# Moving one more tile of a scaling from GpSimd to ScalarE in a two-layer attention and expert kernel, with another split of a shift and another place for routing

### What is the reference?

```python
def _combine(left, right, W):              # left = right shifted by d tokens
    q, k = left, right                     # as (B, T, 4 lanes, 32)
    v = (left + right) @ W
    att = softmax(einsum('btld,btmd->btlm', q, k) * 32 ** -0.5)
    z = einsum('btlm,btmd->btld', att, v)
    z = z * rsqrt(mean(z * z, -1) + 1e-8) / (1, 2, 3, 4)[lane]
    return left + z

# experts: top 2 of 8 by softmax(x @ gate_w.T + gate_b)
h = relu(einsum('nd,edh->neh', x, w1) + b1)
y = einsum('ne,neo->no', dense_gate, einsum('neh,eho->neo', h, w2) + b2)
```

### Which lines change?

ScalarE scales two of the four tiles of `z` in each slot, in eight instructions, and GpSimd the other two, still in one. At the third level (d = 4) the shift within a tile goes as two transfers of 112 and 12 rows instead of one of 124; the semaphore counts follow. VectorE's second routing moves from between slots 2, 3 and 4 to a point inside them, after the softmax's shift and ahead of the sum of squares, and ScalarE's exponential for it comes one slot earlier.

```diff
-        SCALED = 1
+        SCALED = 2
...
+        def left_parts(level):
+
+            return 16 * (1 + 2 * (level + 1) + (level >= 2))
...
-                if d == 1:
-                    sp.dma_start(left_tok[d:P - 15, b], state_ext[0:P - 16, b, 1:TB + 1]).then_inc(s(f"ld_left{b}"), 16)
-                    sp.dma_start(left_tok[P - 15:P, b], state_ext[P - 16:P - 1, b, 1:TB + 1]).then_inc(s(f"ld_left{b}"), 16)
+                if d in (1, 4):
+                    sp.dma_start(left_tok[d:d + 112, b], state_ext[0:112, b, 1:TB + 1]).then_inc(s(f"ld_left{b}"), 16)
+                    sp.dma_start(left_tok[d + 112:P, b], state_ext[112:P - d, b, 1:TB + 1]).then_inc(s(f"ld_left{b}"), 16)
...
-                slot(n + 2, (n + 2) % B, up=divmod(n + 1, B), down=divmod(n, B), then=(lambda: router_exp(1)) if n == 1 else None)
+                slot(n + 2, (n + 2) % B, up=divmod(n + 1, B), down=divmod(n, B), then=(lambda: router_exp(1)) if n == 0 else None)
...
                 softmax_shift(k, b)

+                if beside_exp:
+                    beside_exp()
                 square_sum(*prev)
                 exp_sum(k, b)
...
-            slot(2, 2)
-            route1_logits(1)
-            route1_compare(1, range(0, E1 // 2))
-            slot(3, 3, summed=divmod(0, B))
-            route1_compare(1, range(E1 // 2, E1))
-            route1_ranks(1)
-            route1_gates(1)
-            for k in range(4, E1 * B + 2):
+            def last_gates():
+                route1_ranks(1)
+                route1_gates(1)
+
+            slot(2, 2, beside_exp=lambda: route1_logits(1))
+            slot(3, 3, summed=divmod(0, B), beside_exp=lambda: route1_compare(1, range(E1)))
+            slot(4, 0, summed=divmod(1, B), beside_exp=last_gates)
+            for k in range(5, E1 * B + 2):
                 slot(k, k % B, summed=divmod(k - 3, B))
```

More of the change, by code:

```diff
@@ L510, in sum_inputs @@
             def sum_inputs(k, b):
-                pool.wait_ge(s(f"ld_left{b}"), 32 * (k // B + 1) + 16)
+                pool.wait_ge(s(f"ld_left{b}"), left_parts(k // B))
                 pool.wait_ge(s("xtok_done"), k + 1)
@@ L1168, in left_out @@
             def left_out(k, b):
-                act.wait_ge(s(f"ld_left{b}"), 32 * (k // B + 1) + 16)
+                act.wait_ge(s(f"ld_left{b}"), left_parts(k // B))
                 after(act, s("prod_done"), k)
@@ L1679, in expert_sum, with slot @@
                     tt(part, part, bank[7][:], ALU.add).then_inc(s("ffn_acc"), 1)
-            def slot(k, b, summed=None, ahead_of_mix=None):
+            def slot(k, b, summed=None, ahead_of_mix=None, beside_exp=None):
                 prev = (k - 1, (b - 1) % B)
```

### Where does the old version spend its time?

The page is one execution under the profiler, slowest core; times in us unless marked ns, Lnnn a source line. Parts: engine busy times, 40 slices in busy tenths (PEclk is TensorE's granted clock), DMA queues, the critical chain, the costliest instruction groups (busy, mean ns, idle before and its releaser), DMA issues.

```text
span 528.9 us, 8916 instructions
## 1 busy us (share of the span) xinstructions
PE 498.1 (94%) x2828; PEld 399.9 (76%) x2828; DVE 448.4 (85%) x874; ACT 329.3 (62%) x937; POOL 358.7 (68%) x328
## 2 busy tenths in 40 slices
PE   3999999999999999859999999999999999999993
PEld 2866766776777676559798888988988888988863
DVE  6968877976895687899988989989889989899996
ACT  3542242353226225647887888889889888888743
POOL 3970020022204367679999999999999999999962
PEclk9999999999999999969999999999999999999877
DMA  7534332223233322010111111202102121011002
GB/s 226 216 117 134 115 99 88 100 99 113 93 99 98 108 99 81 21 40 22 40 47 35 49 33 40 61 21 62 40 22 61 31 50 41 22 41 40 22 1 81
DMA packets 26819, 37.09 MB, mean 70 GB/s; under 512 B 4496, under 2 KB 12440, under 8 KB 26644
## 3 DMA queue, kind: packets, MB, share of 16 engines
q1 hardware_dynamic: 26772, 36.52, 22.2%
HBM read 25.75 MB, written 1.31 MB: 51 GB/s over the span
## 4 chain that ended last, share of the span: by engine, by line
PE 73%; DVE 9%; POOL 7%; ACT 4%; DMA 3%; issue 2%; SPq 0%; POOLq 0%; DVEq 0%; ACTq 0%
PE bank L602 69%; PE bank L605 4%; DVE shared L1670 3%; POOL shared L529 3%; DMA left_tok<-state_ext 2%; POOL shared L537 1%; DVE bank L1644 1%; DVE z_ms L1659 1%; DMA x<-in_x 1%; DVE shared L1638 1%; DVE ln_stats L1308 1%; POOL shared L544 1%; DVE shared L1324 1%; ACT shared L1184 1%; POOL state_ext L550 1%
## 5 line engine op out<-in xcount | busy, mean ns | idle before, releaser
L602 PE MATMUL bank<-w,shared 128*128 128x128 f32 x1024 | 123.7, 279 | 0.2
L602 PEld LDWEIGHTS bank<-w,shared 128*128 128x128 f32 x1024 | 117.9, 193 | 5.9 <-ACT shared L1206 5.8
L602 PE MATMUL bank<-xnT_lo,wgu_hi 128*128 128x512 f32 x264 | 119.4, 452 | 1.0 <-ACT shared L1206 0.9
L602 PE MATMUL bank<-xnT_hi,wgu_lo 128*128 128x512 f32 x264 | 104.7, 397 | 0.0
L602 PE MATMUL bank<-xnT_hi,wgu_hi 128*128 128x512 f32 x264 | 103.9, 394 | 0.0
L529 POOL TENSOR_TENSOR shared<-shared 128x1024 f32<-128x1024 f32 x35 | 84.0, 2401 | 11.3 <-DVE shared L1670 11.3
L602 PE MATMUL bank<-shared 128*128 128x512 f32 (+3 forms) x280 | 88.4, 438 | 1.1 <-ACT shared L1032 1.1
L1059 ACT ACTIVATE bank<-bank 128x512 f32<-128x512 f32 x61 | 35.5, 582 | 78.0 <-PE bank L602 77.8
L1206 ACT ACTIVATE shared<-bank,b 128x512 f32<-128x512 f32 x128 | 82.6, 714 | 0.9 <-PE bank L602 0.9
L1670 DVE TENSOR_TENSOR shared<-shared,bank 128x2048 f32<-128x2048 f32 x36 | 82.0, 2277 | 0.0
L602 PEld LDWEIGHTS bank<-shared 128*128 128x128 f32 x280 | 48.9, 190 | 24.5 <-issue 16.2
(11 more groups left out here) (179 smaller groups left out, 767.4 us busy)
## 6 DMA issues: line engine op xcount, KB each, us to landing
shared<-gate_rows SPq DMA_DIRECT2D x122, 128.0 KB, 2.9
w<-in_w SPq DMA_DIRECT2D x8, 256.0 KB, 3.1
shared<-in_w SPq DMA_DIRECT2D x1, 2048.0 KB, 9.5
left_tok<-state_ext SPq DMA_DIRECT2D x16, 128.0 KB
left_tok<-state_ext SPq DMA_DIRECT2D x8, 224.0 KB
left_tok<-state_ext SPq DMA_DIRECT2D x8, 192.0 KB
shared<-in_wd SPq DMA_DIRECT2D x1, 1088.0 KB, 11.3
x<-in_x SPq DMA_DIRECT2D x4, 256.0 KB, 3.9
```

Source lines behind the costliest of these rows:

```text
L602: return nc.tensor.matmul(out, lhsT, rhs, start=start, stop=stop)
```

### How long did it take before?

| | |
|---|---|
| time, median of 3 runs | 531.35 us (530.93 to 532.84) |
| the profiled execution's own time | 530.64 us |
| its span | 528.9 us |
| TensorE busy (share of the span) | 498.1 us (94%) |
| VectorE busy | 448.4 us (85%) |
| GpSimd busy | 358.7 us (68%) |
| ScalarE busy | 329.3 us (62%) |

### Faster or slower?

The edit cost 0.93% of the run time.

The changed kernel takes 536.75 us (536.26 to 537.48, 4 runs) against 531.14 us before; the ratio is 1.0093, with a 95% interval of 1.0063 to 1.0123. The forecast was 541.5 us with a range of 537 to 545: slower, as forecast, but by 5.6 us instead of 10.2, and just under the range.

What follows compares the result with a forecast made beforehand. The prediction took ScalarE's cycle of 8.49 us per slot as the limit: 531.35 + 8.8 (21 steady slots) + 1.6 (nine early slots), drain none, = 541.8 us. It predicted 541.5 us, range 537 to 545, 0.90 slower.

Steps and rivals of the forecast that it cites:

- ScalarE becomes the limit: Last stage, steady slots: ScalarE's new cycle of 7.62 + 0.87 = 8.49 us sets the slot, instead of 8.07 us.
- The wait for VectorE's sum of squares stays and counts as ScalarE's: In each slot ScalarE waits 0.62 us between squaring and roots; inside its own chain, so no slack however late it runs.
- A tile costs 0.87 us of ScalarE: Per slot, the second scaled tile's four small activations add what the present four take, 405.32 to 406.19 us.
- ScalarE's slack was 0.45 us: Per slot, only the wait for GpSimd's mixed values is slack; without its 0.45 us ScalarE's cycle is about 7.62 us.
- the steady stretch: The 21 slots from 314.32 us on lose 0.42 us each, +8.8 us in all.
- The early slots: Nine slots, 239.51 to 314.32 us: 74.81 us become 76.4 at 8.49 each, +1.6 us, though most shift and routing waits go.
- The drain: At the kernel's end, later scaled tiles may cost under 1 us; counted as none.
- The strongest way to a time that is not slower: ScalarE's waits shrink by its added work; slots stay 8.07 us, about 529 us; chances 0.05 faster by over 0.5%, 0.05 within.

### Why was the prediction right in its direction and too high in its size?

The main cause of the measured 5.6 us: the second scaled tile gives ScalarE four more small activations in each slot (one batch of the scan combined beside one expert block), and with them ScalarE's own cycle, its wait for VectorE included, is 8.30 us, longer than the 8.07 us that a slot took before. Over 31 slots that is about 7 us. With that tile taken back and the rest of the change kept, the kernel took 528.57 us, so the tile costs 8.2 us; put alone into the old kernel (531.22 us), it made it 539.64 us, 8.4 us more. The other two parts of the change, the split shift and the moved routing, give 2.65 us back, measured with one tile.

- **ScalarE becomes the limit: right.** The prediction said that ScalarE, which by busy time had 5.8 us of 40 free, would set the slot. With a third tile the slots went to 9.14 us and the kernel to 563.14 us, although GpSimd was relieved again.
- **The wait for VectorE's sum of squares stays and counts as ScalarE's: right.** It was 0.62 us before and 0.63 after. With ScalarE's copy of the shifted state moved into that wait, and nothing else changed, slots fell from 8.30 to 7.93 us and the kernel to 526.32 us.
- **A tile costs 0.87 us of ScalarE: right within 0.03.** In the changed kernel the scalings hold it from 408.94 to 410.65, 1.71 us, instead of 0.87; the third tile added 0.84 per slot.
- **ScalarE's slack was 0.45 us: the step that failed.** The prediction took ScalarE's own cycle as 8.07 - 0.45 = 7.62 us and added the tile to that. The 0.45 us is the idle time that the profile shows ahead of the big square of `z`, while ScalarE waited for GpSimd. Idle time counts from the end of the instruction before (here 410.47 + 0.28 = 410.75 us), and an instruction that need not wait starts before that end. These are the two instructions in ScalarE's timeline, in the kernel before, first fence, and in the changed kernel, second fence:

```profile
410.47 0.28 ACT L1179 ACTIVATE shared<-ssum 128x16 f32<-128x16 f32 x1
411.19 0.63 ACT L1184 ACTIVATE shared<-shared 128x512 f32<-128x512 f32 x1 [0.45 <-POOL shared L537]
```

```profile
406.62 0.26 ACT L1183 ACTIVATE shared<-ssum 128x16 f32<-128x16 f32 x1
406.73 0.66 ACT L1188 ACTIVATE shared<-shared 128x512 f32<-128x512 f32 x1
```

  From start to start that is 0.72 us before and 0.11 us where nothing waits. The slack was 0.72 - 0.11 = 0.61 us. So the slot is 8.07 - 0.61 + 0.84 = 8.30 us, as measured, and not 8.49. That is 0.19 us too much in each of the 30 slots that the prediction counted, 5.7 us in all, more than the whole miss of 4.8 us. Two smaller errors worked the other way: it counted 21 slots in the steady stretch where the trace has 22, and nothing for the drain.
- **The early slots: right in the mechanism, too high by the same error.** The new shift and the new place of routing were expected to take away most of the 2.2 us that nine early slots lost, and the longer cycle to leave +1.6 us. Without the second tile these nine took 72.68 us against 74.81 before, so the gain is there. With it, at 8.30 us, they took 74.83 us: no difference. Of the two waits that the prediction named for these slots, its rows show the one for the shift (1.23 us); the one for routing is elsewhere in that trace, 1.00 us for VectorE:

```profile
257.71 0.26 ACT L1175 ACTIVATE shared<-shared 128x64 f32<-128x64 f32 x1 [1.00 <-DVE shared L1653]
```

- **The drain, the stretch behind the last steady slot, was counted as nothing: too low.** By the traces it became 0.52 us longer than before, and it is 0.86 us longer than with the rest of the change and one tile.

The strongest way to a time that is not slower was that both waits of ScalarE shrink by what it gains in work. The one for GpSimd did, down to nothing. The one for the sum of squares did not move (0.62 and 0.63 us); in this kernel VectorE starts that sum only when ScalarE has squared.

### What carries over to other kernels?

An engine that is busy 85% of the time, as ScalarE was here, can be nearly full: count its waits for an answer to its own last instruction as part of its cycle, and only waits for independent work as slack. Measure that slack from start to start, against the spacing of the same two instructions where nothing waits, and not by the idle time shown. Work that does not depend on the answer belongs into the wait: here one copy put there took 10.4 us off the changed kernel, while moving the tile alone had cost 8.

### What did the runs show of the hardware that was not expected?

Neighbouring instructions of ScalarE overlap by 0.08 to 0.15 us in the changed kernel's steady cycle, except where one waits or needs the other's result. There eight scalings of 0.308 us mean take 1.81 us, so they start every (1.81 - 0.308) / 7 = 0.215 us and overlap by 0.09 us; the small square of 128x16 ahead of the big one of 128x512 overlaps it by 0.15 us (406.62 + 0.26 against 406.73). The Trainium skill, page "ScalarE: Activation LUTs", section "What ACT_TABLE_LOAD costs", says that back-to-back activations overlap by about 93 ns; the scalings agree, and the small square with 0.15 us overlaps more.

The shift at the third level (d = 4) was slow as one transfer of 124 rows. In the kernel before, ScalarE waited for the shifted state in four early slots, 3.6 us in all, once for 1.23 us; with the two new transfers and the new place of routing, and one scaled tile, it had no such wait. But with the second tile alone, and the shift still one transfer, a single wait of 0.20 us was left: ScalarE came to its copy later, and the slow shift was nearly hidden behind it. So the tile, too, takes this wait away, and in the changed kernel the split shift can have gained little.

That the split transfer itself is faster shows in the traces. The lines give the mean busy share of the 16 DMA engines in tenths, and the bandwidth, in 40 slices of one microsecond, from 270 to 310 us. The bytes are much the same (1.63 and 1.67 MB), but they move in longer, lower stretches before, first fence, than in the changed kernel, second fence:

```profile
DMA  3000002222000022210000112210001282210006
GB/s 133 8 0 0 8 6 33 61 76 90 12 0 0 4 37 55 80 74 12 0 0 0 29 29 66 96 59 0 0 0 25 29 227 78 100 59 14 0 0 129
```

```profile
DMA  6000006200000044000000170000000716200002
GB/s 225 27 0 0 8 8 199 59 4 0 16 0 0 0 119 137 6 0 0 0 0 0 37 217 8 0 0 0 25 0 0 225 37 170 92 0 0 0 0 51
```

The Trainium skill, page "DMA: Bandwidth & Descriptors", section "Why a DMA increments its semaphore by 16 and not by 1", says that a copy uses the largest number of DMA engines up to 16 that divides the slowest dimension of both its sides; an estimate by that is 4 engines for 124 rows and 16 for 112. The traces agree in direction, with a busy share of 1 or 2 tenths in most slices of these stretches before and peaks of 4 to 7 tenths in the changed kernel; no run here counted the engines. How the 2.65 us divide between shift and routing is open.
